# A two-layer decoder: zero fill, weight loads and semaphore clears moved to other queues and stages

**Trace summary.** The page is one execution under the profiler, slowest core; times in us unless marked ns, Lnnn a source line. Parts: engine busy times, 40 slices in busy tenths (PEclk is TensorE's granted clock), DMA queues, the critical chain, the costliest instruction groups (busy, mean ns, idle before and its releaser), DMA issues. The chain is left out here.

```text
span 1894.9 us, 32410 instructions
## 1 busy us (share of the span) xinstructions
PE 1545.9 (82%) x9138; PEld 1209.7 (64%) x9138; DVE 1036.2 (55%) x2998; ACT 830.8 (44%) x2724; POOL 642.8 (34%) x740
## 2 busy tenths in 40 slices
PE   2878877776268479999999999968999999779992
PEld 1666656664134368887887888865666666468871
DVE  4333555566554544554455546424777777745485
ACT  2554445453132034444444444425555555345441
POOL 0000000000153544454445544412455554410275
PEclk9876677785598689999999999989999999989996
DMA  3233553440194432111211221010111122045563
GB/s 114 89 127 136 176 171 123 144 151 9 35 278 122 121 75 37 27 26 27 37 27 26 28 35 35 19 41 24 47 60 60 61 62 67 23 143 162 169 198 99
DMA packets 143560, 161.44 MB, mean 85 GB/s; under 512 B 22048, under 2 KB 126272, under 8 KB 143392
## 3 DMA queue, kind: packets, MB, share of 16 engines
q1 hardware_dynamic: 79840, 78.39, 13.9%
q0 software_dynamic: 13824, 36.19, 9.4%
q10 hardware_dynamic: 49728, 44.80, 7.1%
HBM read 89.34 MB, written 69.99 MB: 84 GB/s over the span
## 5 line engine op out<-in xcount | busy, mean ns | idle before, releaser
L1542 POOL TENSOR_TENSOR F_rot<-F_r_cos,F_r_sin 128x512 f32<-128x512 f32 x96 | 123.2, 1288 | 81.0 <-DVE F_r_sin L1638 81.0
L1399 PE MATMUL F_p_proj<-F_high,F_x_high 128*128 128x512 f32 x256 | 115.9, 453 | 19.6 <-ACT F_x_high L1486 11.8
L1456 PE MATMUL F_p_y<-F_wo,F_oT 128*128 128x256 f32 x512 | 121.4, 380 | 0.3 <-ACT F_oT L1515 0.3
L2471 PE MATMUL H_p_gu<-H_w,H_xT 128*128 (+1 forms) x440 | 114.9, 384 | 0.0
L1530 POOL DMA_INDIRECT G_wo<-slot_y,F_rows_at x96 | 93.6, 975 | 43.6 <-issue 26.5
L1509 ACT ACTIVATE F_probs<-F_p_s,F_nmax 128x128 f32<-128x128 f32 x256 | 90.4, 367 | 38.1 <-DVE F_nmax L1643 38.0
L2440 POOL DMA_INDIRECT H_rows<-mix_y,R_at_y x64 | 62.7, 980 | 126.3 <-DMA mix_y<-H_ys 105.4
L1399 PE MATMUL F_p_proj<-F_high,F_x_low 128*128 128x512 f32 x256 | 103.0, 402 | 0.0
L1399 PE MATMUL F_p_proj<-F_low,F_x_high 128*128 128x512 f32 x256 | 102.7, 401 | 0.0
L2028 ACT ACTIVATE G_probs<-G_p_s,G_nmax 128x128 f32<-128x128 f32 x256 | 90.2, 372 | 25.6 <-DVE G_nmax L2166 25.4
L1456 PEld LDWEIGHTS F_p_y<-F_wo,F_oT 128*128 128x128 f32 x512 | 93.8, 191 | 11.4 <-ACT F_oT L1515 0.5
(11 more groups left out here) (387 smaller groups left out, 4218.5 us busy)
## 6 DMA issues: line engine op xcount, KB each, us to landing
mix_x<-C_zeros ACTq DMA_DIRECT2D x38, 1024.0 KB, 8.5
D_w_gu<-L_w_gate_up SPq DMA_DIRECT2D x32, 384.0 KB, 5.2
H_xs<-mix_x SPq DMA_DIRECT2D x94, 128.0 KB, 2.1
mix_y<-H_ys SPq DMA_DIRECT2D x94, 128.0 KB
H_w<-L_w_experts SPq DMA_DIRECT2D x16, 408.0 KB, 3.8
D_w_d<-L_w_down SPq DMA_DIRECT2D x32, 192.0 KB, 6.1
D_raw_weights<-L_w_pack SPq DMA_DIRECT2D x16, 256.0 KB, 5.9
slot_y<-D_ys POOLq DMA_DIRECT2D x32, 96.0 KB, 5.1
```

Source lines behind the costliest of these rows:

```text
L1399: ins = pe.matmul(p_proj[k % 2][:, :], x[:, t, :], w[:, t, k * U:(k + 1) * U], start=(n == 0), stop=(n == len(halves) - 1))
L1456: ins = pe.matmul(p_y[:, 0:D], oT[:, k % 2, j * P:(j + 1) * P], wo[:, h, :], start=(h == 0), stop=(h == NH - 1))
L1542: pool.tensor_tensor(rot[:, k % 2, :], r_cos[:, k % 2, :], r_sin[:, k % 2, :], ALU.add)\
L2471: ins = pe.matmul(p_gu[i % 2][:, 0:2 * F].rearrange("p (m f) -> p m f", m=2), xT[:, i % 2, t, :], w_gu[:, :, t, bass.ds(expert[i] * F, F)] ...
```

**Old kernel.**

| what | value |
|---|---|
| time, median of 3 runs | 1898.89 us (1896.95 to 1899.02) |
| profiled execution, its own time | 1896.76 us |
| its span | 1894.9 us |
| busy TensorE (PE), VectorE (DVE), activation engine (ACT), GpSimd (POOL) | 82%, 55%, 44%, 34% |
| mean granted clock of TensorE | 0.887 |
| `mix_x<-C_zeros`, activation engine's queue | 38 transfers of 1024.0 KB, 8.5 us to landing |
| first stage ends, conv stage begins, latent stage begins | about 507, 618 and 1272 us |
| one row of conv attention in its steady part (first sum to first sum) | 706.19 to 743.71 us, 37.5 us |

**Computes.**

```python
# layer 0, experts
topk_w, topk_ids = _grouped_topk(x @ gate_w, bias)
y = _routed_moe(x, topk_w, topk_ids, w_gate, w_up, w_down)      # gather, 64 experts, weighted sum
shared = silu(x @ ws_gate) * (x @ ws_up) @ ws_down
...
# layer 1, conv attention
qkv = hidden @ W_pack
q, k = _rope(q, cos, sin), _rope(k, cos, sin)
k, v = _causal_conv2(k, conv_k), _causal_conv2(v, conv_v)       # w0 * x_prev + w1 * x
scores = einsum('bqhd,bkhd->bhqk', q, k) / sqrt(HD)             # causal, window of 128
out = einsum('bhqk,bkhd->bqhd', softmax(scores), v) @ W_o
...
# layer 1, experts: top 4 of 16 plus a shared one
```

**Modification.**

- The fill of `mix_x` leaves `front` and the activation engine. SyncE issues it in `conv_attention`, three transfers of 1152 KB in each of the 12 rows of its loop.
- The loads of the conv taps and rope tables are issued by SyncE at the end of `experts`; those of the latent stage's weights by SyncE in `conv_attention`, after the first row's projection.
- A stage's semaphores are cleared by GpSimd at the end of the next stage; the barrier after each stage goes, and one clear with a barrier stays at the end.
- The bands are made ahead of the sum of the first gathered rows.
- In the latent stage a cast of the chosen experts' numbers goes, and four rows rather than two are scattered in the mixture stage.

```diff
-CLEAR = 8
-CLEARS = BLOCKS // CLEAR
+CLEAR_ROWS, CLEARS, CLEAR = 12, 3, 9
+BLOCKS = CLEAR_ROWS * CLEARS * CLEAR
...
@@ front
             sp.wait_ge(z_stored, 16 * NB)
-            sp.wait_ge(s_cleared, 16 * CLEARS)
...
-                    for n in range(3 * b, min(3 * b + 3, CLEARS)):
-                        part = to_clear[n * CLEAR * P:(n + 1) * CLEAR * P].rearrange("(c p) n -> p c n", p=P)
-                        act.dma_start(part, zeros[:, :].unsqueeze(1).to_broadcast([P, CLEAR, D])).then_inc(s_cleared, 16)
@@ experts, SyncE
+            ahead.start(sp)
@@ experts, GpSimd (and at the end of the three later stages)
             run_turns(pool, step)
+            sems.clear_previous()
@@ conv_attention, SyncE
+            blocks = to_clear.rearrange("(r i c p) n -> r i p c n", r=CLEAR_ROWS, i=CLEARS, c=CLEAR)
+
+            def clear(b, i):
+                part = blocks[bass.ds(b, 1), i].rearrange("a p c n -> (a p) c n")
+                sp.dma_start(part, const["zeros"][:, :].unsqueeze(1).to_broadcast([P, CLEAR, D])).then_inc(s_cleared, 16)
...
+                if name == "turn_x" and isinstance(b, int) and b == 1:
+                    sp.wait_ge(projected.sem, projected.at(0, NU))
+                    ahead.start(sp)
...
                 if name == "scale":
...
+                    if not isinstance(b, int):
+                        for i in range(CLEARS):
+                            clear(b, i)
 
             run_rows(sp, order, step, 5, unroll=RING)
+            sp.wait_ge(s_cleared, 16 * CLEARS * CLEAR_ROWS)
@@ conv_attention, activation engine
-            weights.start(act)
...
-                if name == "turn_x" and isinstance(b, int) and b == 1:
-                    ahead.start(act)
@@ conv_attention, VectorE
                 if name == "index":
...
+                    if isinstance(b, int) and b == 1:
+                        make_bands()
...
                 if name == "turn_x":
...
-                    if isinstance(b, int) and b == 0:
-                        make_bands()
@@ latent_attention, VectorE
-                    link(dve.tensor_copy(tidx_f[:, :], tidx[:, :]))
...
-LATE_SCATTERS = 2
+LATE_SCATTERS = NB - A_ROWS
@@ class Semaphores
     def end_layer(self):
-        self.nc.clear_and_free_semaphores(self.held)
+        self.previous, self.held = self.held, []
+
+    def clear_previous(self):
+        self.nc.clear_and_free_semaphores(self.previous)
+        self.previous = []
+
+    def clear(self):
+        self.nc.clear_and_free_semaphores(self.previous + self.held)
         self.nc.all_engine_barrier()
-        self.held = []
```

More of the change, by code:

```diff
@@ L252 @@
 E_MIX, K_MIX = 16, 4
-BLOCKS = E_MIX * NB + 48
-CLEAR = 8
-CLEARS = BLOCKS // CLEAR
+CLEAR_ROWS, CLEARS, CLEAR = 12, 3, 9
+BLOCKS = CLEAR_ROWS * CLEARS * CLEAR
+assert BLOCKS >= E_MIX * NB + 48
 F_MOE = 96
@@ L261, in front @@
 def front(nc, sems, const, x_in, wq, wk, wv, wo, ctx_in, wqT, wkT, wvT, bq, bk, bv, cross_mask,
-          gate_w, bias_rows, token_at, slot_of, weight_of, ahead, x_out, to_clear):
+          gate_w, bias_rows, token_at, slot_of, weight_of, ahead, x_out):
     HP = 32
@@ L375, in front @@
         place6 = sb("C_place6", [P, RB, TOPK], BF16)
-        zeros = sb("C_zeros", [P, D])
         spot = sb("C_spot", [P, RB, TOPK, CAP], BF16)
@@ L380, in front @@
         table = sb("C_table", [E_MOE, CAP])
-        s_cleared = sems("ABC_blocks_cleared")
         p_s = [ps(f"A_p_score{r}") for r in range(R)]
@@ L478, in _ @@
             dve.memset(eps[:, :], EPS).then_inc(s_ones, 1)
-            link(dve.memset(zeros[:, :], 0.0))
+            link(dve.memset(const["zeros"][:, :], 0.0))
             link(dve.memset(earlier[:, RB, :], 0.0))
@@ L1223, in conv_attention @@
 def conv_attention(nc, sems, const, x_in, slot_y, slot_of, weight_of, ws_gate, ws_up, ws_down, weights, ahead,
-                   x_out):
+                   x_out, to_clear):
     NH, NKV, HD = 16, 8, P
@@ L1296, in conv_attention @@
         at_ready = ev("rows_at_ready")
+        s_cleared = sems("F_blocks_cleared")
         xin_loaded = [sems(f"F_xin_loaded{n}") for n in range(RING)]
@@ L1766, in latent_attention @@
         tidx = sb("tidx", [P, 8], U32)
-        tidx_f = sb("tidx_f", [P, 8])
         onehot, at_f, first_slot = routing.onehot, routing.at_f, routing.first_slot
@@ L1791, in latent_attention @@
         logits, tanh_ready = ev("logits"), ev("tanh_ready")
-        route_chain, chosen_ready = ev("route_chain", 7), ev("chosen_ready")
+        route_chain, chosen_ready = ev("route_chain", 6), ev("chosen_ready")
         counted, place_chain, places_ready = ev("counted"), ev("place_chain", 3), ev("places_ready")
@@ L2113, in step @@
                 if (name, k) == ("route", 1):
-                    link(dve.tensor_copy(tidx_f[:, :], tidx[:, :]))
                     link(dve.tensor_tensor(onehot[:, b, :, :],
                                            const["iota"][:, 0:E_MIX].unsqueeze(2).to_broadcast([P, E_MIX, K_MIX]),
-                                           tidx_f[:, 0:K_MIX].unsqueeze(1).to_broadcast([P, E_MIX, K_MIX]), ALU.is_equal))
+                                           tidx[:, 0:K_MIX].unsqueeze(1).to_broadcast([P, E_MIX, K_MIX]), ALU.is_equal))
                     with nc.allow_low_precision(reason="small counts are exact"):
@@ L2633, in __init__ @@
     def __init__(self, nc):
-        self.nc, self.held = nc, []
+        self.nc, self.previous, self.held = nc, [], []
     def __call__(self, name):
@@ L2652, in decoder @@
             {n + "_bf": a["c_" + n] for n in ("ident", "ones", "before", "causal4")})
+        const["zeros"] = ctx.enter_context(nc.sbuf_tensor("zeros", [P, D], F32))
         rows = [nc.dram_tensor(f"rows{n}", (NB, P, D), F32, kind="Internal").ap() for n in range(1, 5)]
@@ L2663, in decoder @@
                       a["ctx"], a["L0_xWqT"], a["L0_xWkT"], a["L0_xWvT"], a["L0_xbq"], a["L0_xbk"], a["L0_xbv"],
-                      a["maskT"], a["L0_gate_w"], a["L0_bias_rows"], token_at, slot_of, weight_of, expert_w, rows[0], mix_x)
+                      a["maskT"], a["L0_gate_w"], a["L0_bias_rows"], token_at, slot_of, weight_of, expert_w, rows[0])
                 sems.end_layer()
@@ L2673, in decoder @@
             conv_attention(nc, sems, const, rows[0], slot_y, slot_of, weight_of, a["L0_ws_gate"], a["L0_ws_up"],
-                           a["L0_ws_down"], conv_w, latent_w, rows[2])
+                           a["L0_ws_down"], conv_w, latent_w, rows[2], mix_x)
             sems.end_layer()
@@ L2681, in decoder @@
         sems.end_layer()
-        kept.end_layer()
+        sems.clear()
+        kept.clear()
 def host_layout(inputs):
```

**Effect.** Change in run time: -6.2%.

| | before | after |
|---|---|---|
| median | 1898.95 us (1896.95 to 1900.89, 4 runs) | 1782.01 us (1774.49 to 1786.39, 4 runs) |
| ratio, 95% interval | | 0.938 [0.934, 0.942] |
| profiled execution | 1896.76 us, span 1894.9 us | 1774.49 us, span 1772.7 us (the fastest of the four) |

What follows compares the result with a forecast made beforehand. The prediction held that engines' instruction streams, not their arithmetic, are waited for. Its terms, 32 + 12 + 3.5 + 5 - 3 = 49.5 us saved, gave 1849 us, within 1830 to 1871 us.

Steps and rivals of the forecast that it cites:

- First stage: Zero fills leave the activation engine's queue, where the copy behind them idles 41.2 us in 13 rows; 32 us expected back.
- TensorE's other waits: First stage: other waits of TensorE may absorb some of the 41.2 us idle time, so 32 us was taken.
- Conv attention's start: Ten weight loads move to SyncE, 12 us; bands made during the first gather's wait, 3.5 us.
- Stage borders: Most of a 10.47 us gap is stores landing and stays; clear and barrier 1 to 2 us at four borders: 5 us.
- The fill in conv attention: 36 fills of 1,152 KB in twelve conv rows, roughly 94 GB/s; gathers start about a row ahead, so 3 us charged.
- the strongest case for a slower end: Fills delay every conv gather, 6 us or more in twelve rows; first stage returns little: about 1910 us; slower 0.03.
- Small terms: The late scatters and the dropped cast were called small, with no figure given.

**Why the prediction was right in direction and wrong in size.**

**The main cause.** The kernel became 117 us faster, and about 85 us of that is the fill leaving the activation engine's queue in the first stage: with the fill put back there and everything else kept, the changed kernel took 1866.9 us (1855.5 to 1879.9) instead of 1782.0 us. The issue of up to three 1 MB transfers a row held that engine up in 13 rows, 41.2 us in all; TensorE ran dry behind it, its granted clock fell from 1.00 to 0.50, and the matmuls behind each wait ran at the lower clock. The rows went from 348.0 to 263.8 us: 30 us of TensorE's idle time and 54 us of its busy time, for the same matmuls, at a mean clock of 0.92 instead of 0.74.

**First stage, forecast 32 us, measured 84 us: the step that failed.** The prediction took the 41.2 us of idle time as the most that could come back and let "TensorE's other waits" absorb some. It priced the wait and not what the wait does to the matmuls after it. For the wait alone its 32 us were right: TensorE's idle time fell by 30.3 us. The 53.9 us by which its busy time fell were put at nothing, though the clock line of the page before (9876677785) stood beside the rows. That the clock carries the larger part was shown from both sides. With 16 more matmuls a row on TensorE during the stall, the fill and its stall untouched, the kernel before fell from 1901.4 to 1865.9 us. With the stall made from plain copies and no transfer, the changed kernel rose from 1782.0 to 1845.3 us, 31 us of waits making the rows 67 us longer. In that run two rows had the same work and the same wait of 2.75 us: one took 27.0 us at a mean clock of 0.68, the other 20.2 us at 1.00.

The Trainium skill, in "TensorE: Matmul & The Clock Gate", section "HAM oscillation — how this bites in real kernels", describes this shape for waits on transfers: a wait in each turn of a loop drops the clock, so that each next turn starts slow. The traces here agree, at 0.50 behind the 3.9 us wait; the wait here was for another engine's issue time, not for data.

**The transfers themselves are not the main cost.** With the same fill issued by SyncE in the first stage behind the row's loads, the rows of the profiled execution took 263.9 us at 200 GB/s, as without any fill. By the median that kernel gained 72 us (1826.6 us), so a cost of the transfers of up to some 12 us stays open. Issued by SyncE ahead of the next row's input load, it gained only 10 us (1891.4 us): the load waited behind the fill (60.4 us in 12 rows) and TensorE ran dry there.

The Trainium skill, in "DMA: Bandwidth & Descriptors", section "Issuing engines are not separate DMA queues", calls the issue time that is saved by another engine "usually small relative to the DMA itself". Here it was 3 to 4 us for the transfers of a row, each of which took 8.5 us to landing, on an engine that TensorE waits for, and worth about 85 us; the measurement decides.

**Conv attention's start, forecast 15.5 us, measured 16.1 us: right in sum.** The activation engine's wait of 12.99 us before the second row's x_high went with its ten weight loads and became one of 2.05 us; with the bands made during the first gather, TensorE's wait of 3.48 us became 0.42 us. When the activation engine first copied queries, the changed kernel was 4.6 us ahead, counted from the stage's start; at the second row's x_high it was 14.9 us ahead. No run made either change alone.

**Stage borders, forecast 5 us, measured 17 us: mis-sized.** The 17 us are 13.6 at the four borders and 3.4 at the program's end. The prediction took the gaps for stores landing, but the experts' last stores landed 2.2 us (median) after their issue. At two borders GpSimd's drain at the block's end came last, 5.3 us behind the experts and 8.5 us behind conv attention; with the clear inside GpSimd's own stream these drains took 0.06 and 0.05 us. With only the semaphore clears moved the kernel before took 1885.1 instead of 1901.4 us, 16 us less. The reason for the long drain is open.

**The fill in conv attention, charged 3 us, measured nothing.** From the first to the last stored row the stage took 534.4 us at 28 GB/s and 534.1 us at 107 GB/s, and in neither trace does VectorE wait for a gather in this stretch. So the strongest case for a slower end, a delay of every gather, did not happen.

**Small terms.** The mixture stage lost 3.2 us (two more rows are scattered there) and the latent stage gained 2.0 us; no run took either apart. The experts stage took 4.4 us less (96.6 instead of 101.0 us), but that is not shown to come of the change: in the runs its unchanged code took 98.0 to 101.0 us, and its changed code 100.0 us twice more.

**What to carry to other kernels.**

Price a wait of TensorE by the granted clock of the stretch behind it as well as by its length: where the page's clock line is below full in a stage full of matmuls, look two microseconds at a time for what lets TensorE run dry. Large transfers belong on an engine that nothing waits for, and in its queue behind, not ahead of, the loads that the next row needs. At a border between stages, read which engine's drain ends last before calling the gap a store's landing.

**What the runs showed of the hardware that was not expected.**

- In eleven of the twelve rows with three fills, the activation engine issued the first two in 1.0 to 1.6 us; the third alone took 2.6 to 3.8 us. The thirteenth row has two fills, issued in 1.0 us: it took 19.9 us at a clock of 1.00, where the changed kernel took 20.2 us. Two fills in every row were not tried.
- With the same added work of 2.5 us a row on the activation engine, one row kept a clock of 1.00 and took 20.2 us, and seven averaged 0.61 to 0.70 and took 26.7 to 28.8 us.
- The same code before the first stored row took 78.9 us in the kernel before and 85.8 and 86.4 us in two of the runs; from 60 to 70 us the clock stood at 0.88 in the first and at 0.50 in the other two.
- GpSimd's drain at the end of a block took 5.3 and 8.5 us in the kernel before, and 0.05 to 0.06 us where it had cleared semaphores inside the block.
